# Loads in the order of need, four placing transfers, an up product among the down products, and 28 turns of the identity at the start

## The chip, the cores and the metric

One core of one Trainium2 chip runs the whole program in one launch. The metric is the device time in microseconds. The timed runs of the kernel before took 1170.37 us in the median of three (1169.94 to 1173.51). The engines are named as in the profile: PE is TensorE (PEld its weight loads), ACT ScalarE, DVE VectorE, POOL GpSimd, SP SyncE, which here only issues transfers.

## The reference

Four blocks on x of 4 x 256 tokens by 512 features, each normalised before and after and added to x:

```python
x = x + _layernorm(_L0_attn_ref(_layernorm(x), Wq, Wkv, Wo))     # 32 heads of 16, one key/value head, ALiBi, causal
x = x + _layernorm(_L0_ffn_ref(_layernorm(x), W, bias, A, Bf, coeffs, scales))   # linear layer + 16 adapters of rank 16
x = x + _layernorm(_L1_attn_ref(_layernorm(x), Wq, Wk, Wv, Wo))  # 32 heads of 128, 8 key/value heads, RoPE, causal
x = x + _layernorm(_L1_ffn_ref(_layernorm(x), W_gate, W_up, W_down))   # silu(x @ W_gate.T) * (x @ W_up.T) @ W_down.T, F = 1376
```

All is in float32. The kernel keeps that precision by splitting each operand in a high and a low part and taking three products: high by high, high by low, low by high (`split_product`, lines 200 to 202).

## The kernel before

The tokens are four batches (`NB`) of two tiles (`BT`) of 128 rows. X, all 1024 x 512 of it, stays in SBUF. Each engine has a program of its own, written out in order, and engines meet only at semaphores; so what stands in front of an instruction on its engine delays it, whatever it needs.

**The start.** SyncE loads the identity, the first batch of X, the key/value weights, all of the query weights, the other three batches of X, then the linear layer's weights (`wf`, `a`, `bf`) and `wo` (lines 345 to 353). VectorE normalises the two tiles, TensorE turns them (`pe_xT`), ScalarE and VectorE split them and the weights, and TensorE makes keys and values (`pe_kv`) and then the four query tiles of 128 features, that is 8 heads each (`pe_q`, j = 0 to 3).

**The queries' way.** Each query tile is split in three bfloat16 parts in one of two staging buffers `q_stage[j % 2]`: ScalarE copies the high part (`act_q`), VectorE subtracts (`dve_q`), ScalarE copies the middle part (`act_q_mid`), GpSimd subtracts the low part (`pool_q_lo`). SyncE then stores the tile in DRAM (`send_q`) and reads it back with head features on partitions (`place_q`): seven transfers of 64 KB, one for each block of 16 rows of `q_aug` (the parts 0, 1, 0, 1, 0, 1, 2). Before the loop of batch 0 all four tiles are sent and placed in turn; `act_q` of tile j waits for the store of tile j - 2 to have landed (`q_sent`).

**The first attention's loop.** 64 steps of two heads, 16 steps a batch (`pe_step`, `dve_step`, `act_step`, `pool_step` and SyncE's loop). At step i TensorE makes the scores (`pe_scores`, L956 and L957), VectorE their masked row maxima (`dve_mask`, L763). After two steps the maxima are turned, split and, by SyncE, written into three rows of `q_aug` (`place_max`, L398, three transfers); five steps later TensorE makes the scores again with the maximum in them (`pe_late`, L979), ScalarE takes the exponential, GpSimd its low part, and after three more steps comes the product with the values. Work of the next batch (its turning, keys, queries) and of the last ones (output product, linear layer) is written among the steps. The first steps of batch 0 also have the adapters' merge (`pe_merge`, `dve_gates`). The second batch's tokens are normalised before the loop, and so is the bias row `bias_hl` made, on which TensorE waits (`masks_made`) before its first score. In batches 1 to 3 SyncE sends and places the next batch's tiles at steps 11, 12, 13 and its own last two at steps 1, 2 and 5.

**The last block.** The 11 weight tiles (`FT`) of 128 hidden features each go through `gate_up` for two halves of the tokens (24 products each: 12 gate, 12 up), SiLU on ScalarE, `gated` on VectorE, high part on ScalarE, low part on GpSimd, and `down` for 8 row tiles of tokens. `down` of a tile is made one tile later, and of the last two tiles together at the end: eight row tiles of six products. After each of these VectorE adds it to `acc` and takes the moments (`post_moments`), GpSimd the inverse deviation (`post_inverse`), ScalarE applies it, and X + acc is formed on GpSimd for rows 0 to 4 and on VectorE, after all moments, for rows 5 to 7 (`LAST_SUMS = NT - 3`). SyncE sends the rows in order.

Of the kernel before, what the change touches and what calls it, by code (L numbers as in the profile page):

```python
# [25 lines left out]
P = 128  # L26
# [3 lines left out]
D = 512  # L30
# [19 lines left out]
LAST_SUMS = NT - 3  # L50
# [154 lines left out]
def layer0(nc, dram, bounce, keep, regions, ahead, X, ps, consts):  # L205
# [54 lines left out]
    wq_raw, wq = weight(sb, "wq0", [P, KD, D])  # L260
# [34 lines left out]
    x_in = [sem(f"x_in{n}") for n in ("_first", "_rest")]  # L295
    wq_in, kv_in, wo_in, wf_in, small_in = sems("wq_in kv_in wo_in wf_in small_in")
# [45 lines left out]
    def sync(sp):  # L342
        tiled = lambda name: dram[name].rearrange("(k p) n -> p k n", p=P)
        rows = dram["x"].rearrange("(n p) d -> p n d", p=P)
        sp.dma_start(X[:, 0:BT, :], rows[:, 0:BT, :]).then_inc(x_in[0], 16)
        sp.dma_start(wkv_raw[:, :, :], dram["wkv0"]).then_inc(kv_in, 16)
        sp.dma_start(wq_raw[:, :, :], tiled("wq0")).then_inc(wq_in, 16)
        for b in range(1, NB):
            sp.dma_start(X[:, b * BT:(b + 1) * BT, :], rows[:, b * BT:(b + 1) * BT, :]).then_inc(x_in[1], 16)
        sp.dma_start(wf_raw[:, :, :], tiled("wf0")).then_inc(wf_in, 16)  # L350
        sp.dma_start(a_raw[:, :, :], tiled("a0")).then_inc(wf_in, 16)
        sp.dma_start(bf_raw[:, :, :], tiled("bf0")).then_inc(wf_in, 16)
        sp.dma_start(wo_raw[:, :, :], tiled("wo0")).then_inc(wo_in, 16)
        for j in range(JT):
            send_q(sp, 0, j)
            place_q(sp, 0, j)
        for i in range(END):
# [10 lines left out]
            if 1 <= b < NB and s == 1:  # L368
                send_q(sp, b, 2)
            if 1 <= b < NB and s == 2:  # L370
                send_q(sp, b, 3)
                place_q(sp, b, 2)
            if 1 <= b < NB and s == 5:
                place_q(sp, b, 3)
            ahead["sync"](sp, b, s)

    def send_q(sp, b, j):

        sp.wait_ge(q_lo, b * JT + j + 1)
        if b:  # L380
            sp.wait_ge(q_in[j], 16 * len(Q_PARTS) * b)
        sp.dma_start(bounce[j], q_stage[j % 2][:, :, :]).then_inc(q_sent[j % 2], 16)

    def place_q(sp, b, j):
# [28 lines left out]
    def pool(pl):  # L413
# [4 lines left out]
        for j in range(JT):  # L418
            pool_q_lo(pl, 0, j)
        pool_v(pl, 0)  # L420
        for t in range(BT):
            ln1.inverse(pl, BT + t, minus_half)
        for i in range(END):
            pool_step(pl, i)
# [52 lines left out]
    def pool_step(pl, i):  # L477
# [28 lines left out]
        if 1 <= b < NB and s in (0, 1):  # L506
# [8 lines left out]
    def scalar(act):  # L515
        sync_consts(act)
        act.wait_ge(kv_in, 16)
        act.activation(wkv[0][:, :, :], wkv_raw[:, :, :], ACT.Copy).then_inc(w_hi, 1)
        act.wait_ge(wq_in, 16)
        for j in range(JT):  # L520
            act.activation(wq[0][:, :, j * P:(j + 1) * P], wq_raw[:, :, j * P:(j + 1) * P], ACT.Copy).then_inc(w_hi, 1)
        for t in range(BT):
            act_xT(act, 0, t, t)
        act_kv(act, 0, 2)
        act_k_mid(act, 0)
        for j in range(JT):
            act_q(act, 0, j)
            act_q_mid(act, 0, j)
        act.wait_ge(small_in, 144)
        act.activation(ones[:, :], pair_rows[:, 0:P], ACT.Copy).then_inc(rows_made, 1)  # L530
        act.activation(bias_hi[:, :], bias_raw[:, :], ACT.Copy).then_inc(rows_made, 1)
        for i in range(END):
            act_step(act, i)

# [92 lines left out]
    def act_step(act, i):  # L627
# [26 lines left out]
        if 1 <= b < NB and s == 0:  # L654
            act_q(act, b, 3)
        if 1 <= b < NB and s in (0, 1):
# [29 lines left out]
    def vector(dve):  # L686
        dve.wait_ge(x_in[0], 16)
        for t in range(BT):
            ln1.stats(dve, t, xrow(0, t))
            ln1.moments(dve, t)  # L690
        lo_part(dve, wkv[0][:, :, :], wkv[1][:, :, :], wkv_raw[:, :, :], w_hi, 1, qkv_lo)
        for t in range(BT):
            ln1.apply(dve, t, xrow(0, t), x_tok[:, t, :])
# [3 lines left out]
        for j in range(1, JT):  # L697
            dve_wq(dve, j)
        dve_k(dve, 0, 2)
        dve_k_lo(dve, 0)  # L700
        dve_v(dve, 0)
# [1870 lines left out]
```

## Time and profile before

| | us |
|---|---|
| median of three timed runs | 1170.37 |
| profiled execution, its own time | 1167.12 |
| its span, first to last instruction | 1165.3 |
| PE busy | 1066.3 (92%) |
| DVE busy | 715.8 (61%) |
| ACT busy | 644.0 (55%) |
| POOL busy | 643.3 (55%) |
| mean granted TensorE clock | 0.969 of full speed |

The span is one execution; busy is the time in which an engine had an instruction in it. An engine waits where its next instruction lacks something that another one signals, and the views name that releaser. The average hides the stages: the head (to some 48 us), the first attention (to some 250 us) and the tail have other limits than the rest. Times in the views are microseconds from the span's start; in groups "mean ns of one" is stated where it is in ns.

### The profile page before, as it was taken

To read this page: it belongs to the slowest core of one execution; us is meant where nothing else is said; L and a number is where in the kernel's file an instruction comes from. 1 tells how busy PE (TensorE), PEld (TensorE's weight loads), DVE (VectorE), ACT (ScalarE), POOL (GpSimd) and SP (SyncE) were. 2 spreads that over 40 slices of the span, in tenths; PEclk is the share of its full clock that TensorE was granted. 3 is DMA by queue.
4 is the path that set the end of the run, shared out by engine and by line. 5 is a ranking of instruction groups with operands and counts; after the bars stand their busy time and mean duration, and the time that the engine had idled before them with its cause. 6 is when DMAs were issued, how large, how long until landed. Compare 5 with 4: busy or idle time off the path is not lost. (4 is left out here: it accounts for less than half of the span.)

```text
span 1165.3 us, 23051 instructions
## 1 busy us (share of the span) xinstructions
PE 1066.3 (92%) x7400; PEld 928.3 (80%) x7400; DVE 715.8 (61%) x2245; ACT 644.0 (55%) x1504; POOL 643.3 (55%) x775
## 2 busy tenths in 40 slices
PE   3578897878889999999999999999999998999994
PEld 3356675658779999999999999999999876888883
DVE  3878787864566566665666666565665764444345
ACT  3478777755566666656666575666666554111112
POOL 1589888874456444535544454563455664544435
PEclk9799999969999999999999999999999998999998
DMA  7212222110101011001101010110110001111101
GB/s 261 63 62 77 70 67 61 55 52 4 35 4 55 2 37 55 36 0 54 36 0 54 36 47 7 36 54 0 36 54 2 1 1 55 55 33 49 54 1 73
DMA packets 37417, 50.39 MB, mean 43 GB/s; under 512 B 4947, under 2 KB 26337, under 8 KB 36451
## 3 DMA queue, kind: packets, MB, share of 16 engines
q1 hardware_dynamic: 36736, 49.27, 12.7%
q8 instruction: 34, 0.56, 0.2%
q10 hardware_dynamic: 614, 0.29, 0.1%
q14 instruction: 33, 0.27, 0.1%
HBM read 44.10 MB, written 5.24 MB: 42 GB/s over the span
## 5 line engine op out<-in xcount | busy, mean ns | idle before, releaser
L200 PE MATMUL bank<-XT_hi,w_hi 128*128 128x256 f32 x768 | 219.2, 285 | 0.0
L202 PE MATMUL bank<-XT_hi,w_lo 128*128 128x256 f32 x768 | 217.0, 283 | 0.0
L201 PE MATMUL bank<-XT_lo,w_hi 128*128 128x256 f32 x768 | 215.7, 281 | 0.0
L1720 ACT ACTIVATE prob<-prob,neg_max 128x128 f32<-128x128 f32 (+1 forms) x256 | 113.3, 445 | 59.8 <-DVE neg_max L1907 59.8
L200 PEld LDWEIGHTS bank<-XT_hi,w_hi 128*128 128x128 f32 x768 | 145.5, 189 | 0.0
L201 PEld LDWEIGHTS bank<-XT_lo,w_hi 128*128 128x128 f32 x768 | 145.1, 189 | 0.0
L202 PEld LDWEIGHTS bank<-XT_hi,w_lo 128*128 128x128 f32 x768 | 145.0, 189 | 0.0
L2100 POOL TENSOR_SCALAR prob<-prob,row_inv 128x128 f32<-128x128 f32 (+1 forms) x256 | 138.0, 559 | 1.0 <-DVE row_inv L1915 1.0
L2092 POOL TENSOR_TENSOR q_rot<-q_rot,sin 128x512 f32<-128x512 f32 x64 | 82.8, 1293 | 80.2 <-ACT q_rot L1687 80.2
L452 POOL TENSOR_TENSOR prob_lo<-prob,prob_hi 128x768 f16<-128x768 f32 x64 | 105.5, 1652 | 15.3 <-ACT prob_hi L601 15.3
L200 PE MATMUL bank<-wo_hi,oT_hi 128*128 128x512 f32 x256 | 106.5, 416 | 2.9 <-DVE q_sum L1883 2.2
L1709 ACT ACTIVATE q_hi<-q_sum 128x512 fp32r<-128x512 f32 x64 | 40.5, 633 | 116.2 <-DVE q_sum L1888 116.2
L2088 POOL TENSOR_TENSOR k_rot<-k_rot,sin 128x256 f32<-128x256 f32 x32 | 23.8, 744 | 144.2 <-ACT k_rot L1687 144.2
L202 PE MATMUL bank<-wo_hi,oT_lo 128*128 128x512 f32 x256 | 101.2, 395 | 0.0
L201 PE MATMUL bank<-wo_lo,oT_hi 128*128 128x512 f32 x256 | 100.7, 393 | 0.0
L763 DVE CUSTOM_DVE_ANT_0 scrap<-bank,causal 128x128 bf16<-128x128 f32 (+1 forms) x256 | 77.3, 349 | 15.3 <-PE bank L957 15.2
L1907 DVE CUSTOM_DVE_ANT_0 prob<-bank,causal 128x128 f32<-128x128 f32 (+1 forms) x256 | 76.4, 353 | 7.4 <-PE bank L202 6.3
L2300 ACT ACTIVATE act_gate<-bank 128x512 f32<-128x512 f32 x22 | 13.2, 599 | 118.0 <-PE bank L202 117.9
L2339 DVE TENSOR_TENSOR h<-bank,act_gate 128x512 f32<-128x512 f32 x22 | 15.2, 692 | 102.4 <-PE bank L202 92.9
L200 PE MATMUL bank<-k_hi,q_hi 128*128 128x128 f32 (+1 forms) x256 | 71.6, 280 | 5.3 <-DVE neg_max L1907 3.7
L593 ACT ACTIVATE prob<-bank 128x512 f32<-128x512 f32 (+1 forms) x128 | 57.0, 486 | 32.4 <-PE bank L980 31.6
L200 PE MATMUL bank<-XT_hi,ffn_w_hi 128*128 128x512 f32 x176 | 70.7, 402 | 2.3 <-DVE XT_lo L1294 2.3
(197 smaller groups left out, 3217.9 us busy)
## 6 DMA issues: line engine op xcount, KB each, us to landing
ffn_raw<-in_ffn_w_dram SPq DMA_DIRECT2D x11, 768.0 KB, 4.3
wo_raw<-in_wo_dram SPq DMA_DIRECT2D x8, 1024.0 KB, 4.8
q_aug<-q_bounce SPq DMA_DIRECT2D x112, 64.0 KB, 2.4
w_raw<-in_w_dram SPq DMA_DIRECT2D x7, 1024.0 KB, 5.8
w_raw<-in_w_dram SPq DMA_DIRECT2D x7, 512.0 KB, 4.0
q_bounce<-q_stage SPq DMA_DIRECT2D x16, 192.0 KB, 2.0
X<-in_x_dram SPq DMA_DIRECT2D x4, 512.0 KB, 9.4
out_dram<-X SPq DMA_DIRECT2D x8, 256.0 KB, 2.0
```

The costliest lines, as they stand in the source:

```text
L200: pe.matmul(out, lh, rh, start=first, stop=False)
L201: pe.matmul(out, lh, rl, start=False, stop=False)
L202: return pe.matmul(out, ll, rh, start=False, stop=last)
L452: pl.tensor_tensor(prob_lo[:, p % 4, :], prob[:, p % 3, :], prob_hi[:, p % 4, :], ALU.subtract).then_inc(lo_out, 1)
L593: act.activation(prob[:, p % 3, cols], ps[bank][:, 0:width], ACT.Exp, scale=SC0).then_inc(done, 1)
L763: dve.tensor_tensor_reduce(scrap[:, x, c0:c1], ps[x][:, c0:c1], causal[:, 2 * P - (c1 - c0):2 * P], -1.0, 3e38, ALU.add, ALU.min, neg_max[ ...
L1709: act.activation(q[b % 2][0][:, 2 * p:2 * p + 2, :], q_sum[:, :, :], ACT.Copy).then_inc(q_hi, 1)
L1720: act.activation(prob[:, h, c0:c1], prob[:, h, c0:c1], ACT.Exp, bias=neg_max[:, h, qb:qb + 1], scale=-1.0, accum_out=row_sum[:, h, qb:qb + ...
L1907: dve.tensor_tensor_reduce(prob[:, h, c0:c1], ps[BS[h % 2]][:, c0:c1], causal[:, 2 * P - (c1 - c0):2 * P], -SC1, 3e38, ALU.add, ALU.min, n ...
L2088: pl.tensor_tensor(k_rot[:, :], k_rot[:, :], sin[:, :], ALU.mult).then_inc(k_sin, 1)
L2092: pl.tensor_tensor(q_rot[:, :, :], q_rot[:, :, :], over_pair(sin), ALU.mult).then_inc(q_sin, 1)
L2100: pl.tensor_scalar(prob[:, h, c0:c1], prob[:, h, c0:c1], row_inv[:, h, qb:qb + 1], 1.0, ALU.mult, ALU.mult)\
```

## The change

Five edits.

1. **Loads by need.** X's first batch is loaded in two tiles, then the key/value weights and the query weights of tile 0, then the other three tiles' and batch 1 of X, the linear layer's weights; then tile 0 of the queries is sent and placed, `wo` loaded, tile 1 sent and placed, and batches 2 and 3 of X loaded. Query tiles 2 and 3 are sent and placed in the loop of batch 0 as in the others.
2. **Four placing transfers.** The weight columns are laid out so that a tile's partitions are feature by head, and the DRAM buffer is part by partition; two blocks of 16 rows are then one run of 32 rows: three transfers of 128 KB and one of 64 KB, each row 4 KB without a gap. The store writes runs of 512 bytes.
3. **The order at the start** on each engine follows: the first query tile ahead of the keys; query tiles 2 and 3 end in the loop; batch 1 is normalised among it; the bias row is made in step 1, and TensorE waits for it only at its first use.
4. **28 turns of the identity** on TensorE into an unused bank before the first tokens.
5. **The last weight tile.** Of the second half of the tokens the gate product is made, then the down products of rows 0 and 1, then its up product, then rows 2 to 7; `gate`, `high`, `gated` and the additions follow that order; and one row's sum goes from GpSimd to VectorE (`LAST_SUMS = NT - 4`).

```diff
-LAST_SUMS = NT - 3
+LAST_SUMS = NT - 4
...
-        sp.dma_start(X[:, 0:BT, :], rows[:, 0:BT, :]).then_inc(x_in[0], 16)
-        sp.dma_start(wkv_raw[:, :, :], dram["wkv0"]).then_inc(kv_in, 16)
-        sp.dma_start(wq_raw[:, :, :], tiled("wq0")).then_inc(wq_in, 16)
-        for b in range(1, NB):
-            sp.dma_start(X[:, b * BT:(b + 1) * BT, :], rows[:, b * BT:(b + 1) * BT, :]).then_inc(x_in[1], 16)
+        for t in range(BT):
+            sp.dma_start(xrow(0, t), rows[:, t, :]).then_inc(x_in[t], 16)
+        sp.dma_start(wkv_raw[:, :, :], dram["wkv0"]).then_inc(kv_q0_in, 16)
+        sp.dma_start(wq_raw[:, 0, :, :], dram["wq0"][0]).then_inc(kv_q0_in, 16)
+        sp.dma_start(wq_raw[:, 1:JT, :, :], dram["wq0"][1:JT].rearrange("j p k n -> p j k n")).then_inc(q_x1_in, 16)
+        sp.dma_start(X[:, BT:2 * BT, :], rows[:, BT:2 * BT, :]).then_inc(q_x1_in, 16)
...
+        send_q(sp, 0, 0)
+        place_q(sp, 0, 0)
         sp.dma_start(wo_raw[:, :, :], tiled("wo0")).then_inc(wo_in, 16)
-        for j in range(JT):
-            send_q(sp, 0, j)
-            place_q(sp, 0, j)
+        send_q(sp, 0, 1)
+        place_q(sp, 0, 1)
+        for b in range(2, NB):
+            sp.dma_start(X[:, b * BT:(b + 1) * BT, :], rows[:, b * BT:(b + 1) * BT, :]).then_inc(x_in[2], 16)
...
-        parts = bounce[j].rearrange("(h d) s q -> s d h q", d=HD0)
-        for slot, part in enumerate(Q_PARTS):
-            sp.dma_start(q_aug[slot * HD0:(slot + 1) * HD0, 8 * j:8 * j + 8, :], parts[part]).then_inc(q_in[j], 16)
+        rows = bounce[j].rearrange("s (d h) q -> (s d) (h q)", d=HD0)
+        heads = slice(8 * j, 8 * j + 8)
+        for slot in range(0, 6, 2):
+            sp.dma_start(q_aug[slot * HD0:(slot + 2) * HD0, heads, :], rows[0:2 * HD0, :]).then_inc(q_in[j], 16)
+        sp.dma_start(q_aug[6 * HD0:ROWS, heads, :], rows[2 * HD0:3 * HD0, :]).then_inc(q_in[j], 16)
...
     def scalar(act):
         sync_consts(act)
-        act.wait_ge(kv_in, 16)
+        act.wait_ge(kv_q0_in, 32)
         act.activation(wkv[0][:, :, :], wkv_raw[:, :, :], ACT.Copy).then_inc(w_hi, 1)
...
+        act_wq(act, 0)
         for t in range(BT):
             act_xT(act, 0, t, t)
+        act_wq(act, 1)
+        act_q(act, 0, 0)
+        act_wq(act, 2)
+        act_q_mid(act, 0, 0)
+        act_wq(act, 3)
         act_kv(act, 0, 2)
         act_k_mid(act, 0)
...
+        act_q(act, 0, 1)
+        act_q_mid(act, 0, 1)
...
     def tensor(pe):
         pe.wait_ge(consts_in, 16)
+        for n in range(28):
+            pe.transpose(ps[3][:, 0:P], ident[:, :], ident[:, :])
         for t in range(BT):
             pe_xT(pe, 0, t, t)
+        pe.wait_ge(xT_lo, BT)
+        pe_q(pe, 0, 0)
         pe.wait_ge(qkv_lo, 1)
         pe_kv(pe, 0, 2)
-        pe_q(pe, 0, 0)
+        pe_q(pe, 0, 1)
         pe_v(pe, 0)
...
-        pe.wait_ge(masks_made, 1)
...
+        def ending(pe, f, n):
+            pair = lambda rows: down(pe, (f - 1, f), f - 1, 1 - n, rows)
+            gate_up(pe, f, n, 0)
+            gate_up(pe, f, n, 1, (0,))
+            pair(range(0, 2))
+            gate_up(pe, f, n, 1, (1,))
+            pair(range(2, NT))
...
-            for c in range(C):
-                gated(dve, f, c)
-            if not ends(f):
-                add(f - 1)
+            gated(dve, f, 0)
+            if ends(f):
+                add(f - 1, range(0, 2))
+            gated(dve, f, 1)
+            add(f - 1, range(2 if ends(f) else 0, NT))
```

## Rows read from the trace of the kernel before

**Rows 1.** Busy time by stretch: us, busy (x count) per engine, PE clock, DMA, GB/s.
```profile
9.00:15.00 6.00, 2.12 (x9) 1.57 (x10) 2.86 (x6) 3.15 (x6) 0.37 (x2) 1.00 1.06 387
...
32.00:48.00 16.00, 8.54 (x43) 4.55 (x43) 14.54 (x63) 1.98 (x5) 6.43 (x13) 0.69 0.33 99
```

**Rows 2.** Waits of the first 33 us: us in total, times, longest.
```profile
ACT q_stage L564 <- DMA q_bounce<-q_stage: 5.6, 2, 4.0
```

**Rows 3.** Timeline, 22 to 50 us: start, us, operation [idle before <- releaser].
```profile
32.52 0.27 PE L956 MATMUL bank<-k_aug,q_aug 115*128 115x128 bf16 x1 [8.21 <-DVE bias_hl L706]
...
36.90 0.28 DVE L763 CUSTOM_DVE_ANT_0 scrap<-bank,causal 128x128 bf16<-128x128 f32 x1
...
47.29 0.38 PE L979 MATMUL bank<-q_aug,k_aug 118*128 118x512 bf16 x1
```

**Rows 4.** Timeline of SyncE's queue, 0 to 150 us.
```profile
22.30 0.35 SPq L382 DMA_DIRECT2D q_bounce<-q_stage  x1
24.18 3.17 SPq L391 DMA_DIRECT2D q_aug<-q_bounce  x7
...
43.85 24.32 SPq L398 DMA_DIRECT2D q_aug<-nm_rows  x15
...
70.21 3.16 SPq L391 DMA_DIRECT2D q_aug<-q_bounce  x7
73.42 2.55 SPq L398 DMA_DIRECT2D q_aug<-nm_rows  x3
```

**Rows 5.** Transfers issued from 0 to 60 us: count, KB each, median us to landing.
```profile
q_aug<-q_bounce SPq DMA_DIRECT2D x28, 64.0 KB, 2.3
...
wo_raw<-in_wo_dram SPq DMA_DIRECT2D x1, 1024.0 KB, 12.7
q_bounce<-q_stage SPq DMA_DIRECT2D x4, 192.0 KB, 2.1
...
ident_sb<-in_ident_dram SPq DMA_DIRECT2D x1, 64.0 KB, 4.4
```

**Rows 6.** Timeline, 0 to 22 us.
```profile
9.21 2.00 PE L912 MATMUL bank<-ident_sb,x_tok 128*128 128x128 f32 x8 [9.21 <-DVE x_tok L193]
...
10.75 2.19 ACT L521 ACTIVATE wq_hi<-wq_raw 128x512 fp32r<-128x512 f32 x4 [3.58 <-DMA wq_raw<-in_wq_dram]
...
14.89 0.42 PE L200 MATMUL bank<-xT_hi,wkv_hi 128*48 128x256 f32 x1 [3.67 <-DVE xT_lo L684]
...
17.69 0.38 ACT L544 ACTIVATE vT<-bank 16x256 f32<-16x256 f32 x1 [3.78 <-PE bank L202]
...
18.05 0.28 PE L200 MATMUL bank<-xT_hi,wq_hi 128*128 128x256 f32 x1
...
20.22 0.38 ACT L564 ACTIVATE q_stage<-bank 128x256 bf16<-128x256 f32 x1
```

**Rows 7.** TensorE's timeline in the loop, 60 to 100 us.
```profile
77.07 0.39 PE L979 MATMUL bank<-q_aug,k_aug 118*128 118x512 bf16 x1 [1.95 <-DMA q_aug<-nm_rows]
```

**Rows 8.** VectorE's timeline, 1120 to 1166 us.
```profile
1139.11 0.69 DVE L2339 TENSOR_TENSOR h<-bank,act_gate 128x512 f32<-128x512 f32 x1 [4.88 <-PE bank L202]
1140.45 0.69 DVE L2363 TENSOR_TENSOR acc<-acc,bank 128x512 f32<-128x512 f32 x1 [0.65 <-PE bank L202]
...
1153.05 0.69 DVE L2363 TENSOR_TENSOR acc<-acc,bank 128x512 f32<-128x512 f32 x1
```

**Rows 9.** GpSimd's timeline, 1120 to 1166 us.
```profile
1140.54 1.30 POOL L2398 TENSOR_TENSOR h_lo<-h,h_hi 128x512 fp32r<-128x512 f32 x1 [1.80 <-ACT h_hi L2304]
...
1150.58 1.27 POOL L1252 TENSOR_TENSOR X<-X,acc 128x512 f32<-128x512 f32 x1
...
1152.68 1.27 POOL L1252 TENSOR_TENSOR X<-X,acc 128x512 f32<-128x512 f32 x1
...
1157.87 2.93 POOL L1252 TENSOR_TENSOR X<-X,acc 128x512 f32<-128x512 f32 x2
```

**Rows 10.** SyncE's queue, 1120 to 1166 us.
```profile
1151.88 10.75 SPq L2530 DMA_DIRECT2D out_dram<-X  x8
```

More of the change, by code:

```diff
@@ L367, in sync @@
                 place_q(sp, b + 1, 1)
-            if 1 <= b < NB and s == 1:
+            if within(b) and s == 1:
                 send_q(sp, b, 2)
-            if 1 <= b < NB and s == 2:
+            if within(b) and s == 2:
                 send_q(sp, b, 3)
                 place_q(sp, b, 2)
-            if 1 <= b < NB and s == 5:
+            if within(b) and s == 5:
                 place_q(sp, b, 3)
@@ L505, in pool_step @@
             pool_q_lo(pl, b + 1, s - 10)
-        if 1 <= b < NB and s in (0, 1):
+        if within(b) and s in (0, 1):
             pool_q_lo(pl, b, 2 + s)
@@ L653, in act_step @@
             act_q(act, b + 1, 2)
-        if 1 <= b < NB and s == 0:
+        if within(b) and s == 0:
             act_q(act, b, 3)
-        if 1 <= b < NB and s in (0, 1):
+        if within(b) and s in (0, 1):
             act_q_mid(act, b, 2 + s)
@@ L852, in dve_step @@
             dve_q(dve, b + 1, 2)
-        if 1 <= b < NB and s == 0:
+        if within(b) and s == 0:
             dve_q(dve, b, 3)
@@ L872, in dve_step @@
             dve_gates(dve)
+        if b == 0 and s == 1:
+            dve_bias(dve)
     def dve_stats(dve, b, s):
@@ L880, in dve_stats @@
             t = (s - 3) // 4
+            if b == 0 and t == 0:
+                dve.wait_ge(x_in[2], 16 * (NB - 2))
             ln1.stats(dve, (b + 2) * BT + t, xrow(b + 2, t))
@@ L1037, in pe_ffn @@
             pe.wait_ge(x1T_lo, b * BT + t + 1)
+            if b == 0 and t == 0:
+                pe.wait_ge(masks_made, 1)
             pe.matmul(ps[6 + t][:, :], ones[:, :], bias_hl[:, :], start=True, stop=False)
@@ L2241, in sync, with gate_up @@
         sp.dma_start(raw[(FT - 1) % 2][:, :], dram["ffn_w"][FT - 1]).then_inc(raw_in[(FT - 1) % 2], 16)
-    def gate_up(pe, f, n, c):
+    def gate_up(pe, f, n, c, halves=(0, 1)):
         slot = slot_of(f, c)
         pe.wait_ge(gu_lo, f + 1)
-        for up, done in ((0, gate_done), (1, up_done)):
+        for up in halves:
+            done = (gate_done, up_done)[up]
             if past(turn_of(f, c), 2):
@@ L2253, in gate_up, with down @@
             last.then_inc(done, 1)
-    def down(pe, tiles, f, n):
-        for t in range(NT):
+    def down(pe, tiles, f, n, rows=range(NT)):
+        for t in rows:
             c, ts = t // (NT // C), slice(t % (NT // C) * P, (t % (NT // C) + 1) * P)
@@ L2323, in step @@
         def step(f, n):
-            for c in range(C):
-                gate(act, f, c)
-            for c in range(C):
-                high(act, f, n, c)
+            gate(act, f, 0)
+            if ends(f):
+                high(act, f, n, 0)
+            gate(act, f, 1)
+            if not ends(f):
+                high(act, f, n, 0)
+            high(act, f, n, 1)
         over_tiles(act, step)
@@ L2368, in add @@
                     stream.post_moments(dve, 1, t)
-            if isinstance(f, int) and f == FT - 2:
-                for t in range(LAST_SUMS, NT):
-                    stream.add(dve, 1, t)
         add(0)
         over_tiles(dve, step)
-        add(FT - 2)
+        for t in range(LAST_SUMS, NT):
+            stream.add(dve, 1, t)
     def split(pl, f, n, cols, hi, lo, used, count):
```

96 lines of the change are left out of this document (49 added, 47 removed).

## Prediction

> **What bounds the kernel now.** I read the profile by stage. The page shows the whole: TensorE busy for 92% of a span of 1165.3 us, the throttle's clock low only near the start. So nothing in the long middle can give time unless TensorE stands still there; the change touches the start, the transfers of the first attention, and the end. First the busy time by stretch: DMA runs at 387 GB/s at 9 to 15 us, and from 32 to 48 TensorE is busy 8.5 of 16 us, at a mean granted clock of 0.69, while VectorE is busy 14.5 [rows 1]. Then the waits of the first 33 us: ScalarE's copy of a query tile waited twice, 5.6 us in all, for the previous tile's transfer to DRAM to land, because there are two staging buffers [rows 2]. The timeline shows what that leads to: the first scores started at 32.52, released by the bias row (`bias_hl`), which stood behind all four query tiles; the first mask only at 36.90, and the first `pe_late` (L979), where the full rate begins, at 47.29 [rows 3]. SyncE's queue shows the ladder: store at 22.30, seven placing transfers in 3.17 us, next store, and the first three key-maximum transfers at 43.85 [rows 4]. So the path to 47.29 is: first query tile, store, place, next tile, ..., masks, maxima. Behind it TensorE, VectorE, ScalarE and GpSimd are all closely coupled, so I count a shift of the first `pe_late` one for one.
>
> **The head.** Terms first. A store lands 2.1 us after issue, a placing transfer 2.3 us, the identity 4.4 us [rows 5]. Seven placings issue in 3.17 us, 0.45 each, so four take 1.8 [rows 4]. They carry the same bytes (448 KB) in runs eight times as long; stores now write runs of 512 bytes instead of 1536. For a store no row shows that form: placings that read 512-byte runs land in 2.3, so I keep 2.0 to 2.1; the far end is the slowest landing of this pair, the forecast of a rival below.
>
> The identity, issued at 0.74, lands at 5.1, and the 28 turns start. Eight turns took 2.00 us at 9.21 [rows 6], 0.22 apart once the drain of the last is taken off. 28 at that pace end at 11.3; all at half of it would end at 8.2. The products of 256 columns took 0.41 us at 14.89 and 0.28 at 18.05 [rows 6]: the lower and the upper of the clock's two levels (1.2 and 2.4 GHz), the rise falling inside an unbroken run of products. I take 10.3 to 10.7, a rise somewhere within the turns. The first tokens are normalised before that (9.2 now, less with a half-size load), so the turns delay their turning by about 1.3 us, and repay it: the token turns then take 0.9, and the twelve products of a query tile 1.5 instead of 2.6. The tiles' splits, no longer behind four weight copies (2.19 us at 10.75 [rows 6]), need 0.6 on ScalarE and 0.7 on VectorE, so the first query product starts at 12.7 and its tile is done at 14.5. It was 19.1, because the key product came first at 14.89.
>
> From ScalarE's copy of that tile to its store is 20.22 to 22.30, 2.1 us [rows 4, 6]. One weight copy of 0.55 stands between now, beside VectorE's share. Store at 16.7, landed 18.7, four placings issued by 20.5, landed 22.4. Then `wo` is issued, 1 MB: 2.7 us at 387 GB/s, from about 21.5 to 24.2. The second tile follows on ScalarE after two weight copies (1.1) and the key copies and splits (17.69 to 20.22, 2.5 [rows 6]): copied at 19.1, store issued at 21.2, but behind `wo` in the rings; it lands at 26.0. ScalarE's copy of the fourth tile needs that landing, and VectorE now has that tile's rest (0.4) ahead of its first mask. First mask at 27.0 instead of 36.90.
>
> From first mask to `pe_late` were 10.4 us; the bias row (0.7) is moved in among them: 38.1. SyncE's side: placings of tile 1 to 27.8, two loads of X to 28.7 (1 MB, moved by 32.2), stores of tiles 2 and 3 behind them, landed 33.3, four placings to 35.1. Only then the three key-maximum transfers, 0.64 each, to 37.0, plus the 1.5 us that they took from their end to 47.29: 38.5. I take this, the later one. The wait that was `bias_hl` becomes the landing of the second store, and SyncE's order is late next. Gain 47.3 - 38.5 = 8.8 us. Edits costed at nothing: the wait for X of batches 2 and 3 at step 3 (landed 33.5, VectorE there at 35), weights of the linear layer (issued before the first store, needed at 28), bias row (needed in batch 2), the normalisation of batch 1 (fills VectorE while it waits for the store). Were that cover gone, the last would cost 2.6 us. Bounds for the head: 6 and 13.
>
> **The loop.** Three times `pe_late` stood still for key maxima because SyncE was issuing seven placings ahead of them; the first is 1.95 us, at 77.07 [rows 7]: the placings of 70.21 ran 3.16 us and the maxima followed at 73.42 [rows 4]. Three issues fewer free 1.35. With 1.1 to 1.35 in each of three places it is 3.8 at most, nothing at least (TensorE may wait for VectorE instead). I take 2.5, two thirds.
>
> **The end.** Before, the last up product released `gated` at 1139.11 and the first pair of down products its addition at 1140.45, 1.34 us for six products [rows 8]. After, rows 0 and 1 come twelve products ahead of the second up product: VectorE adds them at 1137.7 and 1139.5, in time it spent waiting; `gated` comes 2.8 later, at 1141.9, and row 2 is ready at 1143.2, as before. Five rows later, at 1.75 to 1.80 each, row 7's addition starts at 1152.1 instead of 1153.05. That is 0.9. TensorE does the same products, and the halves of `h` they need are ready: `h_lo` of the second half, ready at 1141.8 now [rows 9], is ready at 1144.6, half a microsecond ahead of its first product at 1145.1. If that cover fails it is a stall of under 1 us. It holds back GpSimd's first inverse until 1144.6 (it was 1142.3). GpSimd then needs 2.1 for an inverse and an addition (1150.58 to 1152.68 [rows 9]), four of them until 1154.3, three more inverses until 1157.0. Now it ended with two additions, 2.93 us from 1157.87, to 1160.80 [rows 9]; these are VectorE's now. ScalarE's last apply to 1157.8, VectorE's last addition to 1158.6. SyncE had four of eight results to send after 1160.80, 10.75 us over all [rows 10]; it has one, which takes 2.5 instead of 4.5. End at 1161.1 instead of 1165.3; I take 4.0, bounds 2.5 and 5.
>
> **Sum.** 8.8 + 2.5 + 4.0 = 15.3 us, against the profiled execution: span 1165.3 to 1150.0, its time 1167.1 to 1151.8. The median shown, 1170.37, is 3.25 above that execution; I subtract from the median: **1155 us**.
>
> **Rivals.**
>
> (1) The turns don't raise the clock. They then end at 11.3, the token turns at 13.1, and the first query tile, its products at 0.41 us, at 16.8: 2.3 later than forecast, carried down the ladder. 13.0 gained, 1157.4. For: eight turns at 9.21 ran at the lower level and were followed by products at the same [rows 6]. Against: they were few, and followed by 3.7 us of idling; no row shows a long run of turns. The Trainium skill, TensorE: Matmul & The Clock Gate, section PE-mode transpose, says that the upper level doesn't engage in transpose mode, as it isn't counted as busy time the same way; by that this rival holds, and no row here shows it.
>
> (2) The second store isn't held by `wo`. It lands at 23.2, first mask 24.2, maxima landed 35.7: 18.1 gained, 1152.3. For: rings may drain unequally. Against: loads landed in their order, `wo` last, 12.7 us after issue [rows 5].
>
> (3) Stores in short runs land late, by 1.9 each (as much again); three are in the ladder: 5.7 lost, 9.6 gained, 1160.8.
>
> (4) Slower. The placing transfer has 32 rows of 4 KB instead of 128 runs; were it given to one DMA engine, 387 / 16 = 24 GB/s, a query tile's 448 KB would take 18.5 us, four of them 74 us a batch against about 47 now, and the key maxima stand behind them: over 80 us lost in four batches, about 1250. It decides once a tile's drain exceeds the 5 us that it takes now, that is under four engines. Against: transfers of 16 rows land in 2.3 us, seven in flight [rows 5].
>
> (5) The change moves nothing: what the head gains is awaited elsewhere in batch 0, and the end is bound by the last transfer: 1169.
>
> **Chances.** Forecast 0.48, (1) 0.22, (2) 0.12, (3) 0.10, (4) 0.03, (5) 0.05. A measurement tells about 0.3%, 3.5 us, from no change: faster 0.92, same 0.05, slower 0.03. Range 1149 to 1161: it holds the forecast with its bounds and rivals (1) to (3).
>
> **What would show it.** L979 first at 38.5 (36 to 41) and its releaser the key-maximum transfer; first store at 16.7; a second store landing about 5 us after issue, with ScalarE waiting for it; products of the first query tile of 0.28 us (0.41 means rival 1); the three stalls at L979 shorter by about 1.3; four results sent by 1156, the last addition VectorE's. Wrong would be a first `pe_late` earlier than 36, or a loop from it to the second attention that has grown by more than 2 us.

## The result and the profile after

The changed kernel took 1158.22 us in the median of four runs (1157.73 to 1159.56), the kernel before 1171.94 beside it: ratio 0.9883, interval 0.9857 to 0.9909, so 13.7 us less. Once more, in the last comparison (`e12_changed_again`, six runs), it took 1158.11, ratio 0.9893 (0.9874 to 0.9913). The forecast of 1155 was 3.2 low, inside its range.

The two traces show only 9.4 of it (spans 1165.3 and 1155.9): the traced execution of before was itself 3.3 to 4.8 us faster than the medians of its kernel. I take the traces first. A late product is one of TensorE's second scores (`pe_late`), with the maximum in them; the first of them ends the head.

The changed kernel's head, timeline of TensorE (columns as in [rows 3]):

```profile
4.80 5.03 PE L919 MATMUL bank<-ident_sb 128*128 128x128 f32 x28 [4.80 <-DMA ident_sb<-in_ident_dram]
9.66 1.04 PE L937 MATMUL bank<-ident_sb,x_tok 128*128 128x128 f32 x8
...
12.50 0.28 PE L201 MATMUL bank<-xT_lo,wq_hi 128*128 128x256 f32 x1
...
41.02 0.61 PE L1004 MATMUL bank<-q_aug,k_aug 118*128 118x512 bf16 x1 [0.65 <-DMA q_aug<-nm_rows]
```

The eight turns of the tokens take 1.04 us where they took 2.00, and the products of the first query tile 0.28 [rows 6]: the upper of the clock's levels, behind 28 turns. I read the level from these durations: the views give a granted clock of 1.00 for 7 to 15 us in the kernel before, in this one and in the one without turns below. The first late product is at 41.02 instead of 47.29 [rows 3], 6.27 us earlier. SyncE's queue shows what it waits for (against [rows 4]):

```profile
16.20 0.37 SPq L386 DMA_DIRECT2D q_bounce<-q_stage  x1
18.27 1.27 SPq L396 DMA_DIRECT2D q_aug<-q_bounce  x3
19.58 0.42 SPq L397 DMA_DIRECT2D q_aug<-q_bounce  x1
20.05 0.43 SPq L356 DMA_DIRECT2D wo_raw<-in_wo_dram  x1
20.85 0.38 SPq L386 DMA_DIRECT2D q_bounce<-q_stage  x1
26.72 1.26 SPq L396 DMA_DIRECT2D q_aug<-q_bounce  x3
28.02 0.42 SPq L397 DMA_DIRECT2D q_aug<-q_bounce  x1
28.48 1.16 SPq L360 DMA_DIRECT2D X<-in_x_dram  x2
29.68 1.00 SPq L386 DMA_DIRECT2D q_bounce<-q_stage  x2
34.89 2.28 SPq L396 DMA_DIRECT2D q_aug<-q_bounce  x3
37.22 0.42 SPq L397 DMA_DIRECT2D q_aug<-q_bounce  x1
37.69 5.90 SPq L404 DMA_DIRECT2D q_aug<-nm_rows  x6
```

One placing is three transfers and one, 1.7 us. The second store leaves at 20.85, behind `wo`, and the queue goes on only at 26.72, as ScalarE does:

```profile
26.78 0.38 ACT L578 ACTIVATE q_stage<-bank 128x256 bf16<-128x256 f32 x1 [6.11 <-DMA q_bounce<-q_stage]
```

The first key-maximum transfer starts at 37.69, behind the third placing. (A placing is the set of transfers that brings one query tile back into `q_aug`.)

The loop and the long middle. I mark the start of the second attention by GpSimd's first rotation of keys between 350 and 400 us. Behind it the kernels with the new ending but without the further edits of `e3` and `e7` (experiments below) take 796.8 to 797.0 us; the two traces with the old ending take 800.05 and 799.00. GpSimd's timeline of before:

```profile
365.25 0.74 POOL L2088 TENSOR_TENSOR k_rot<-k_rot,sin 128x256 f32<-128x256 f32 x1
```

and of after:

```profile
359.06 0.73 POOL L2115 TENSOR_TENSOR k_rot<-k_rot,sin 128x256 f32<-128x256 f32 x1
```

6.19 us earlier: against the trace of before, the loop has kept the head's gain and added nothing. The stalls did get shorter. Of 1.95 us at 77.07 [rows 7], 1.13 at 82.73 and 1.97 at 179.86, the first and third are left, with 1.21 and 1.30, beside two new ones of 0.23 and 0.24:

```profile
71.55 0.39 PE L1004 MATMUL bank<-q_aug,k_aug 118*128 118x512 bf16 x1 [1.21 <-DMA q_aug<-nm_rows]
...
166.43 0.39 PE L1004 MATMUL bank<-q_aug,k_aug 118*128 118x512 bf16 x1 [1.30 <-DMA q_aug<-nm_rows]
```

But the lead over the trace of before, 6.3 us at the first late product, is 4.8 at the fifth, 6.8 at the 13th, 4.9 at the 18th and 6.5 at the 64th. Between the 17th and the 18th TensorE ran at the lower level for two microseconds and more, where it had the upper one before (columns as in [rows 1]; the changed kernel, then before):

```profile
88.00:90.00 2.00, 2.00 (x21) 1.74 (x20) 1.58 (x10) 1.39 (x3) 2.00 (x3) 0.50 0.00 0
```

```profile
94.00:96.00 2.00, 2.00 (x29) 1.95 (x28) 1.97 (x11) 1.73 (x4) 2.00 (x4) 1.00 0.00 0
```

The end, from that mark: 800.05 us before, 796.84 after, 3.2 less. VectorE (against [rows 8]):

```profile
1135.68 0.69 DVE L2380 TENSOR_TENSOR h<-bank,act_gate 128x512 f32<-128x512 f32 x1 [0.66 <-PE bank L202]
...
1140.23 0.18 DVE L164 BATCH_NORM_AGGREGATE post_mv<-post_six 128x2 f32<-128x6 f32 x1 [1.81 <-ACT acc L186]
...
1147.84 0.69 DVE L2405 TENSOR_TENSOR acc<-acc,bank 128x512 f32<-128x512 f32 x1
...
1152.81 0.69 DVE L1279 TENSOR_TENSOR X<-X,acc 128x512 f32<-128x512 f32 x1 [1.01 <-ACT acc L186]
```

The last addition is VectorE's, as planned, but a wait of 1.81 us stands at row 2's moments. GpSimd shows its cause:

```profile
1137.11 1.29 POOL L2437 TENSOR_TENSOR h_lo<-h,h_hi 128x512 fp32r<-128x512 f32 x1 [7.06 <-ACT h_hi L2342]
1138.36 0.55 POOL L176 TENSOR_TENSOR post_rstd<-post_var_eps,minus_half 128x1 f32<-128x1 f32 x1
...
1150.08 0.92 POOL L176 TENSOR_TENSOR post_rstd<-post_var_eps,minus_half 128x1 f32<-128x1 f32 x1 [0.53 <-DVE post_var_eps L168]
1151.10 0.83 POOL L179 TENSOR_SCALAR post_shift<-post_mv,post_rstd 128x1 f32<-128x1 f32 x1
```

The norm has two slots, so row 2's moments need row 0 applied; its inverse stood behind `h_lo`, at 1138.36.

### The profile page after: what moved, and what is told of

The parts are those of the page before. It is cut to its first block and busy times, and to the rows that moved or that the text cites. A ratio compares the mean times of both kernels' runs of the same rounds, so it can differ in the third digit from the quotient of the medians.

```text
span 1155.9 us, 23062 instructions
## 1 busy us (share of the span) xinstructions
PE 1072.7 (93%) x7428; PEld 933.5 (81%) x7428; DVE 716.4 (62%) x2246; ACT 643.7 (56%) x1504; POOL 640.8 (55%) x774
```

## The experiments

My first theory after the result: the head is set by SyncE's order, the loop takes back a part of any gain by where the clock falls, and the ending by GpSimd's queue. The first four kernels are the changed one with one thing altered; `e1` to `e12` are the labels by which the text names them.

**Without the turns (`e1`).**

```diff
-        for n in range(28):
-            pe.transpose(ps[3][:, 0:P], ident[:, :], ident[:, :])
```

> The changed kernel without the 28 turns of the identity. Theory: the turns raised TensorE's clock (they took 5.03 us for 28, so some ran at the upper level) and that is worth up to 2 us on the way to the first query store. Without them the token turns and the first query products run at the lower level (0.41 us a product of 256 columns instead of 0.28), but the tokens are turned at once, at 7.9 instead of 9.7: the first store comes at 16.2 +- 0.7, the first pe_late within 1 us of 41.0, the time within 2 us of the changed kernel's. Rival (my prediction's arithmetic): the products cost 1.1 us more and the turns had cost 1.3 of delay, so nothing is left. Rival that the turns matter: first store 1 us or more later, first pe_late 2 us or more later, 1160 or more.

1157.12 us (1156.16 to 1159.97), ratio 0.9889 (0.987 to 0.9908): as the changed kernel. TensorE of this run:

```profile
7.88 2.02 PE L935 MATMUL bank<-ident_sb,x_tok 128*128 128x128 f32 x8 [7.88 <-DVE x_tok L193]
...
11.69 0.41 PE L201 MATMUL bank<-xT_lo,wq_hi 128*128 128x256 f32 x1
```

The lower level, which the turns had lifted. But without them everything starts earlier by what they occupy: first query product at 11.31 instead of 12.27, first store issued at 16.47 instead of 16.20, and `wo` holds the second one either way (issued at 21.15 and 20.85). The turns raise the clock, but no gain from it shows: in the second trace of the changed kernel (`e12`) the first store leaves at 16.74, so 16.47 lies between two executions of one program, and the time is the same.

**The second store ahead of `wo` (`e2`).**

```diff
-        sp.dma_start(wo_raw[:, :, :], tiled("wo0")).then_inc(wo_in, 16)
         send_q(sp, 0, 1)
+        sp.dma_start(wo_raw[:, :, :], tiled("wo0")).then_inc(wo_in, 16)
         place_q(sp, 0, 1)
```

> The changed kernel with the store of query tile 1 issued ahead of the load of wo instead of behind it. Theory: the second store landed 5.9 us after its issue (20.85 to 26.7) because it queued behind 1 MB of wo in the same rings; ahead of it it lands in 2.1, at 23.0, the first mask comes at 23.8 instead of 27.5, and the first pe_late 2 to 3.5 us earlier than 41.0 (SyncE's order after it takes the rest): 1155.5. Rival: the store itself is slow, because it writes runs of 512 bytes: it still lands 5 us after issue and nothing moves.

1157.64 us (1156.6 to 1158.3), ratio 0.9887 (0.987 to 0.9903). The store lands at once, as SyncE's queue and TensorE show in turn:

```profile
21.04 0.38 SPq L386 DMA_DIRECT2D q_bounce<-q_stage  x1
21.47 0.48 SPq L357 DMA_DIRECT2D wo_raw<-in_wo_dram  x1
23.25 1.25 SPq L396 DMA_DIRECT2D q_aug<-q_bounce  x3
```

```profile
38.10 0.61 PE L1004 MATMUL bank<-q_aug,k_aug 118*128 118x512 bf16 x1 [2.24 <-DMA q_aug<-nm_rows]
```

So the prediction's mechanism (held by `wo`) is right, and it costs 2.9 us at the first late product. Against before, the gain is 9.9 us by the 13th late product, but 5.7 from the 18th on. In between TensorE waited 1.63 us for key maxima (at 85.75), and its granted clock was 0.50 to 0.51 from 84 to 90 us. The 1155.5 that I had expected was not reached.

**GpSimd's inverses ahead of the low part of the second half (`e3`).**

```diff
-        step(FT - 1, (FT - 1) % 2, False)
+        low(pl, FT - 1, (FT - 1) % 2, 0)
+        for t in range(2):
+            stream.post_inverse(pl, 1, t)
+        low(pl, FT - 1, (FT - 1) % 2, 1)
```

> The changed kernel with GpSimd's inverse of rows 0 and 1 placed ahead of the low part of the second half of h in the last weight tile. Theory: in the changed kernel VectorE stood 1.8 us at row 2's moments (1138.4 to 1140.2), because the moments have two slots and row 0's apply had not read its slot; the apply waited for GpSimd's inverse, which stood behind h_lo. With the inverses first the stall goes, the last moments come 1.8 us earlier, and the end 1.5 to 2.5 us earlier: 1156.2. Rival: GpSimd's four pairs of inverse and addition (2.1 us each) set the end, not VectorE; then the end moves by under 1 us.

1154.92 us (1149.98 to 1159.42), ratio 0.9852 (0.9826 to 0.9879). VectorE at the same place:

```profile
1141.93 0.18 DVE L164 BATCH_NORM_AGGREGATE post_mv<-post_six 128x2 f32<-128x6 f32 x1
```

The wait is gone (row 2's line carries none), and the way from the mark to the end is 795.03 instead of 796.84: 1.8 us, the wait's own size. Yet the profiled run, its slowest, has a span of 1157.6, longer than the changed kernel's: its first attention, the same code, was 3.5 us slower.

**Turns in TensorE's waits (`e4`).** Forty, ten, four, five and seven turns of the identity ahead of steps 1 to 5.

```diff
+        for n in range({1: 40, 2: 10, 3: 4, 4: 5, 5: 7}.get(i, 0)):
+            pe.transpose(ps[3][:, 0:P], ident[:, :], ident[:, :])
```

> The changed kernel with turns of the identity in TensorE's waits of the first steps too: 40 ahead of the scores of step 1, then 10, 4, 5 and 7 ahead of steps 2 to 5, into a bank that is not in use yet. Theory: between the first pe_late and the fifth the changed kernel gave back 1.5 us of what it had gained (6.3 to 4.8), because TensorE stood at the lower clock level from 25 to 36 and again from 39 to 46 us, through a merge (3.5 us for four products instead of 1.9) and the keys of batch 1. With the waits filled the clock stays up: the merge of step 2 takes 1.9, first pe_late 1 to 2 us earlier, fifth at 51 instead of 53.8: 2 to 3 us in all, 1155.7. Rival: the waits are not what brings the clock down, or VectorE sets the pace there anyway: under 1 us.

1157.44 us (1154.14 to 1158.6), ratio 0.988 (0.986 to 0.99). Busy time by stretch (columns as in [rows 1]), this kernel and then the changed one:

```profile
24.00:32.00 8.00, 5.82 (x50) 4.90 (x48) 4.62 (x21) 2.74 (x6) 2.53 (x3) 1.00 0.68 209
32.00:40.00 8.00, 5.82 (x38) 3.83 (x38) 7.90 (x39) 0.60 (x1) 2.46 (x4) 1.00 0.54 174
40.00:48.00 8.00, 6.32 (x41) 3.99 (x41) 4.12 (x23) 5.98 (x13) 3.85 (x5) 1.00 0.22 61
48.00:56.00 8.00, 6.94 (x63) 5.83 (x64) 6.07 (x34) 5.51 (x11) 7.28 (x8) 0.79 0.01 2
```

```profile
24.00:32.00 8.00, 2.45 (x12) 1.31 (x13) 4.76 (x21) 2.74 (x6) 2.52 (x3) 0.59 0.67 219
32.00:40.00 8.00, 5.63 (x22) 2.60 (x22) 6.87 (x33) 0.60 (x1) 1.57 (x4) 0.71 0.51 157
40.00:48.00 8.00, 7.36 (x33) 4.81 (x33) 3.85 (x25) 4.88 (x10) 4.16 (x4) 0.63 0.20 58
48.00:56.00 8.00, 6.99 (x74) 5.51 (x73) 7.31 (x38) 6.73 (x14) 6.64 (x8) 1.00 0.02 4
```

The clock can be held at 1.00 through the whole start. It buys 1.7 us at the second late product and nothing at the fifth (53.80 against 53.79): the clock is lower at 48 to 56 us instead, 0.79 against 1.00. The rival, under 1 us, holds.

**The ending alone (`e5`)**, on the kernel before: the functions of the last layer from the changed kernel, `LAST_SUMS = NT - 4`, all else old.

> The kernel before with nothing but the ending of the changed kernel (up product among the down products, VectorE's rows added early, four final additions on VectorE). Its head and first attention are those of the kernel before. First theory, parts that add up: the ending is worth 3.2 us, what the two traces show between the last weight tile and the end (spans 9.4 apart, 6.2 of it already there ahead of the tail), so about 1167.3 against 1170.5, with the 1.8 us wait of VectorE at row 2's moments in the trace. Rival, the ending is worth the 4.0 us of the prediction and VectorE's wait belongs to something else: 1166.5 and no such wait. Second rival, the ending is worth nothing by itself since the last GpSimd inverse sets it: 1170.5. In addition: if the loop of the first attention varies from run to run by where the clock falls, its 64th late product lies 1 to 4 us from that of the kernel before (by the records of this run), though the code up to there is the same; if it does not vary, they agree within 0.3 us.

1166.5 us (1162.33 to 1170.15, 12 runs) against 1168.36: ratio 0.998 (0.9966 to 0.9994), that is 0.7 to 4.0 us. From the mark to the end 796.96, as in the changed kernel, with the same wait of 1.81 at row 2's moments: 3.1 us by the trace, as the first theory had it, and independent of the head. But up to the mark the code is that of before, and it reached it 2.6 us later (367.84). At the first late product it was 0.8 earlier; at the 17th:

```profile
94.55 0.39 PE L979 MATMUL bank<-q_aug,k_aug 118*128 118x512 bf16 x1 [1.65 <-DMA q_aug<-nm_rows]
```

A wait of 1.65 us that the trace of before has not. The placing at 86.23 took SyncE 4.24 us instead of 3.16, the key maxima came later, and the granted clock averaged 0.72 at 94 to 100 us, where before has 1.00.

**Seven placings again (`e6`)**, in the changed kernel, same order and layout.

```diff
-        for slot in range(0, 6, 2):
-            sp.dma_start(q_aug[slot * HD0:(slot + 2) * HD0, heads, :], rows[0:2 * HD0, :]).then_inc(q_in[j], 16)
-        sp.dma_start(q_aug[6 * HD0:ROWS, heads, :], rows[2 * HD0:3 * HD0, :]).then_inc(q_in[j], 16)
+        for slot, part in enumerate((0, 1, 0, 1, 0, 1, 2)):
+            sp.dma_start(q_aug[slot * HD0:(slot + 1) * HD0, heads, :], rows[part * HD0:(part + 1) * HD0, :]).then_inc(q_in[j], 16)
```

> The changed kernel with seven placing transfers of 16 rows instead of four (three of 32 rows and one of 16); order, layout in DRAM and everything else unchanged. First theory, as the prediction has it: each placing takes SyncE three issues more, 3 x 0.42 = 1.3 us, so the load of wo and the second store leave 1.3 us later (22.1 instead of 20.85) and the first late product stands at 42.3 instead of 41.0; inside the loop the longer issue stands ahead of the key-max transfers and brings back the second stall; in all 1159.5 to 1160.5. Rival, SyncE's issues are covered throughout and only the order of the head counted: 1158.2, as the changed kernel. Second rival, narrow placings land so much later that the start moves by over 2 us: over 1161.

1165.34 us (1159.98 to 1167.99, 12 runs), ratio 0.996 (0.9945 to 0.9976). Three more issues per tile cost 0.0077 of the time against the changed kernel's 0.9883, 9.0 us, uncertain by 3 to 4, as two ratios with their intervals are subtracted; against `e12`'s 0.9893 it is 7.8. I had expected 1.3 to 2.3. The second rival has the size (over 1161, over 2 us at the start) but not the cause: the placings land in 2.2 us here, in 2.6 in the changed kernel. SyncE's queue:

```profile
28.60 3.10 SPq L396 DMA_DIRECT2D q_aug<-q_bounce  x7
...
38.05 3.69 SPq L396 DMA_DIRECT2D q_aug<-q_bounce  x7
41.79 4.29 SPq L403 DMA_DIRECT2D q_aug<-nm_rows  x6
```

Three placings stand in one row ahead of the first key maxima (41.79, not 37.69), and the first late product is at 45.13, 4.1 later. I had counted one of them. In this execution the turns took longer (see the last section) and the first store left at 17.40, not 16.20; beside `e7`, whose turns were as slow (17.26), the first late product is 3.7 later, near three times the 1.3 of a placing's longer issue. The rest comes in the loop, with both stalls of before back (1.12 and 1.15 us) and one of 2.10 at the 17th late product.

**Three additions on GpSimd (`e7`)**, with the inverses of `e3`: `LAST_SUMS = NT - 5`, five rows on VectorE.

> The changed kernel with GpSimd's inverses of rows 0 and 1 ahead of the low part of the second half (as e3_inverse_first), and GpSimd adding three rows at the end instead of four, VectorE five instead of four. Theory: VectorE's moments wait for GpSimd's queue (two slots of the norm). e3 took the 1.8 us wait away (first acc addition to the end of the last addition 22.05 us in the changed kernel, 20.27 in e3); one addition of 1.3 us less on GpSimd takes away the two waits of 0.34 and 0.38 as well: 19.6 us here, 1155.7 by the median against 1158.2. Rival, VectorE's own five additions (0.63 each) are then the bound and give it back: 20.3 us, 1156.4. Head and first attention are those of the changed kernel: how far its 64th late product lies from that of the changed kernel shows the variation of the loop alone.

1154.67 us (1152.24 to 1158.64), ratio 0.9874 (0.9854 to 0.9895). From the mark to the end 795.28 us, no better than `e3`'s 795.03: the rival holds, VectorE's fifth addition gives back the small waits. This head had the slow turns, and its mark is at 361.52.

**All together (`e8`)**: `e7`, the store ahead of `wo`, turns in the waits (here 30, 8, 4, 5 and 7).

> e7_three_sums with the second store ahead of the load of wo (e2_store_first) and turns of the identity in TensorE's waits of the first five steps (e4). First theory, what is won at the start is lost in steps 14 to 17 or wherever the clock falls: the start (first late product at about 38) is 3 us earlier than in the changed kernel, and the time is that of e7, about 1155.7. Rival, start and clock add up: 2 to 3 us below e7, about 1153.

1155.73 us (1151.86 to 1157.15), ratio 0.988 (0.9859 to 0.99). First late product 39.23, mark 358.56, span 1153.9, the shortest of all traces, but by the times it can't be told from `e7` or `e3`. By the times the first theory held. The traces don't decide it: beside the changed kernel the start's 1.8 us is 0.5 at the mark, beside `e7` its 2.2 us is 3.0 there.

**Four placings alone (`e9`)**, in the kernel before, with the layout they need.

> The kernel before with nothing but the four placing transfers (and the layout of the query weights and of the DRAM buffer that they need); order of the loads, of the head and the ending as before. First theory, SyncE's issues are a serial path of their own, whatever the order of the head: putting the seven back into the changed kernel cost 4.1 us at the first late product and 3 to 5 more in the loop, so four alone save 3 x 1.3 = 3.9 us or more in the ladder (first late product at 43.4 instead of 47.29, at 42.1 if the fourth placing counts too) and some 3 in the loop: about 1161.5 against 1168.4. Rival, the two parts need each other: with the old order the ladder is set by ScalarE's waits for landings and the bias row, four placings then give only the stalls of the loop, 1.1 to 1.35 each: 1166.

1163.8 us (1159.57 to 1168.3, 10 runs) against 1170.14, ratio 0.9956 (0.9938 to 0.9974). SyncE and TensorE:

```profile
37.53 1.23 SPq L392 DMA_DIRECT2D q_aug<-q_bounce  x3
38.80 0.42 SPq L393 DMA_DIRECT2D q_aug<-q_bounce  x1
42.69 15.06 SPq L400 DMA_DIRECT2D q_aug<-nm_rows  x9
```

```profile
37.09 0.29 PE L958 MATMUL bank<-k_aug,q_aug 115*128 115x128 bf16 x1 [4.27 <-DVE neg_max L765]
...
48.08 0.63 PE L981 MATMUL bank<-q_aug,k_aug 118*128 118x512 bf16 x1
```

The time lies between the two expectations, the first late product is the rival's. SyncE stands ready 3.5 us before it has anything to send, and the first late product is no earlier (no releaser: TensorE comes to it through its own queue). In the old order masks and scores set the head; four placings shorten only the loop. Both edits are needed for 41.0: the changed kernel with seven placings 45.1, new placings alone 48.1. Of the 4.5 us by which this trace is shorter than that of before, only 1.7 is there at the 64th late product (247.94 against 249.63). Another 1.8 comes from there to the mark (361.80), with no placing left to send, and 1.0 behind the mark, in code that is the same: in 296 to 308 us the granted clock was 1.00, in the same stretch of before (298 to 310) 0.86. So of 3.45 at the mark about half can't be credited to the placings.

**Two placings (`e10`)**, in the changed kernel: the six slots by one transfer that reads its source three times.

```diff
-        for slot in range(0, 6, 2):
-            sp.dma_start(q_aug[slot * HD0:(slot + 2) * HD0, heads, :], rows[0:2 * HD0, :]).then_inc(q_in[j], 16)
+        pair = rows[0:2 * HD0, :]
+        thrice = type(pair)(tensor=pair.tensor, offset=pair.offset, ap=[[0, 3]] + list(pair.ap))
+        sp.dma_start(q_aug[0:6 * HD0, heads, :], thrice).then_inc(q_in[j], 16)
```

> The changed kernel with a tile placed by two transfers instead of four: one of 96 rows that reads the high and middle rows three times (a stride of zero), one of 16. Same bytes. First theory, the number of issues is what counts: 2 x 0.42 less for each placing, three of them ahead of the first key maxima, so first late product at 38.5 instead of 41.0 and the time 2.5 to 4 below the changed kernel's. Rival, at four the other engines already set the pace, or the loop gives it back: the first late product earlier, but the time within 1 us of the changed kernel's. Second rival, one long transfer is spread over fewer DMA engines or lands later than three: first late product over 41, and slower.

1194.67 us (1192.72 to 1201.21), ratio 1.0221 (1.0194 to 1.0248): 25 us slower than before. Placings issued at 82.19 and 85.92; stretches behind them (columns as in [rows 1]), and TensorE:

```profile
88.00:90.00 2.00, 0.46 (x5) 0.19 (x3) 0.97 (x5) 0.38 (x1) 1.62 (x2) 1.00 0.22 71
90.00:92.00 2.00, 0.00 (x0) 0.00 (x0) 0.00 (x0) 0.00 (x0) 0.00 (x0) 1.00 0.20 78
92.00:94.00 2.00, 1.45 (x8) 0.93 (x9) 0.27 (x3) 0.59 (x1) 0.00 (x0) 0.59 0.19 80
```

```profile
92.55 0.61 PE L1005 MATMUL bank<-q_aug,k_aug 118*128 118x512 bf16 x1 [4.09 <-DMA q_aug<-nm_rows]
```

All four computing engines stand still from 90 to 92 us while the DMA engines are 0.20 busy, a little over three of sixteen, at 78 GB/s (24 each, the prediction's figure for one). The key maxima wait behind; the first late product is at 57.65, after a wait of 7.70, and so it is the expectation's second rival that holds. The Trainium skill, DMA: Bandwidth & Descriptors, section Rules for kernel authors, says that an outermost dimension below 16, such as a zero-stride repeat of c copies, confines a transfer to at most c engines; with c = 3 the trace agrees. This is the prediction's fourth rival, in another kernel: it put the turning point under four engines.

**Two placings in the combination (`e11`).**

> e8_together (second store ahead of wo, turns in TensorE's waits, GpSimd's inverses first and three of its additions) with the two placing transfers of e10. If the parts add up: the 2.5 of the ending as in e7, and 2.5 or more from the placings: 1151 to 1152 by a kernel before of 1168.4. Rival, VectorE and TensorE set the loop and nothing is left to gain there: as e7 and e8, 1155.

1192.12 us (1189.21 to 1193.65), ratio 1.019 (1.017 to 1.021); neither theory, the same drain on three engines.

**The changed kernel again (`e12`).**

> The changed kernel once more, unaltered, beside e9 to e11 on the same chip. It says how far two profiled executions of one program lie apart within the first attention: by the theory that the place where the clock falls and SyncE's transfers drain differently from run to run, up to 2 to 4 us at the 64th late product with the head equal to 0.5 us; by the rival that the differences seen between kernels with the same loop were made by their edits, under 0.3 us. Time 1157 to 1159.

1158.11 us (1155.95 to 1160.76), ratio 0.9893 (0.9874 to 0.9913). First late product 40.82, 64th 243.00 (before: 41.02, 243.14), but between them it lay 1.6 us ahead from the 18th to the 30th. Mark 359.80. At the point that I had named, the 64th late product, the two lie 0.14 apart: by its own number the rival holds, not the theory's 2 to 4 us. But they part by up to 1.6 us on the way and by 0.7 at the mark. Between either of them and `e3` or `e7`, the same code up to there, it is 1.7 to 3.5 at the mark, so the same code can differ by more than the one kernel traced twice shows.

The numbers side by side; mark is the second attention's first rotation, "from mark" the rest of the span:

| kernel | ratio | first late product | mark | from mark |
|---|---|---|---|---|
| before | 1 | 47.29 | 365.25 | 800.05 |
| changed | 0.9883 | 41.02 | 359.06 | 796.84 |
| changed again | 0.9893 | 40.82 | 359.80 | 797.00 |
| no turns | 0.9889 | 40.50 | 359.16 | 796.84 |
| store first | 0.9887 | 38.10 | 359.59 | 796.91 |
| inverse first | 0.9852 | 41.87 | 362.57 | 795.03 |
| turns in waits | 0.9880 | 41.24 | 359.27 | 796.93 |
| three sums | 0.9874 | 41.43 | 361.52 | 795.28 |
| together | 0.9880 | 39.23 | 358.56 | 795.34 |
| before + ending | 0.9980 | 46.46 | 367.84 | 796.96 |
| before + four placings | 0.9956 | 48.08 | 361.80 | 799.00 |
| changed, seven placings | 0.9960 | 45.13 | 368.26 | 796.84 |

No variant beats the changed kernel by its time for certain: the intervals overlap. `e3`'s 1.8 us at the end is seen in the trace, three times (`e3`, `e7`, `e8`).

## Why the prediction was right, and where not

The forecast, faster by an amount that measures, with its range, was right. By its steps, against the traced execution: 15.3 us forecast, 9.4 traced; the missing 5.9 is 2.5 in the head, 2.6 in the loop, 0.8 at the end.

- **The head, 8.8 forecast, 6.3 measured.** Right: the first store at 16.7 (16.20), the second one held by `wo` until 26.0 (26.7, ScalarE waiting 6.11), first mask 27.0 (27.54), the key maxima as the releaser. Mis-sized were two terms of SyncE's ladder: the two stores behind X land at 34.9, not 33.3, and the third placing then took 2.75 us to issue instead of 1.8. Together 2.5, all of 38.5 against 41.02, which lies at the edge of the 36 to 41 given. (In `e12` the placing took 1.7 and the stores landed at 35.74, for the same sum.)
- **One for one.** That a shift of the first `pe_late` counts one for one failed. The shift is 9.2 us in `e2` and 5.7 at the mark; in `e9` it is 0.8 the other way, and the mark is 3.45 earlier. What takes it back isn't isolated: it goes with stretches of lower granted clock, and `e4`, which removed one of them, got another.
- **The loop, 2.5 forecast, none traced** (6.27 at its start, 6.19 at the mark). The size of the stalls was right: the three are 2.5 us shorter together. The step that failed is that this reaches the end of the loop: 1.5 us of lead is lost from the first to the fifth late product and 2.0 from the 13th to the 18th. With seven placings in the same order the stalls return, and the mark is 5.7 to 9.2 later than in the four traces with four. But one pair of traces doesn't give the size: from the first late product to the mark the executions with seven placings took 318.0, 321.4 (`e5`) and 323.1 (`e6`), those with four and the changed head 318.0, 319.0 (`e12`), 320.7 (`e3`) and 320.1 (`e7`). The trace of before was the best of the first three. The means differ by 1.4; up to the 64th late product `e9` is 2.5 shorter than before (199.9 against 202.3), beside `e5`'s 205.6.
- **What the placings are worth** was the step most off. The prediction gave their shorter issue a share in the loop and one placing in the head. Alone they are worth 0.0044 of the time, 5.1 us (3.0 to 7.3); taken out of the changed kernel, 9.0, give or take 3 to 4. The ending alone is 2.3 (0.7 to 4.0), so of 13.7 there remain 2.4 to 6.3 for the new order of the head with its turns. That is a remainder with all these errors in it: no run has the new order alone in the kernel before.
- **The end, 4.0 forecast, 3.2 measured.** The time from VectorE's first product `h` of the last weight tile to the end is 31.8 us before and 31.7 in `e9`, 28.6 to 28.7 in the changed kernel, `e12` and `e5`. The step that failed is row 7's addition: forecast 0.9 earlier, it starts at 1147.84, which is 1.0 later once the 6.2 brought along are taken off 1153.05 [rows 8]; the wait of 1.81 at row 2 accounts for it. The prediction had seen that `h_lo` holds back GpSimd's first inverse, and did not follow who waits for that. `e3` takes the wait away and gains 1.8.
- **Rival 1** (the turns don't raise the clock) is out: 28 turns in 5.03 us and eight in 1.04 behind them. The rule of the Trainium skill that I set beside it, TensorE: Matmul & The Clock Gate, section PE-mode transpose, disagrees with this trace, and the measurement decides. Its price, 2.3 us, for turns that delay and don't raise the clock, no run tests: `e1` leaves out the delay as well, and shows that the turns aren't needed at all. Rival 2 (the second store not held) is what `e2` made; it gained 2.9 at the first late product, as priced, and nothing in the time. Rival 3 (stores land late) is out, they landed in 2.2 us. Rival 4 (a placing on few DMA engines) is out for this change and was made by `e10`.

Open: the medians differ by 12.0 to 13.7, the traces by 9.4. That the traced execution of before was a fast one accounts for it in size (`e5`, the same code up to the mark, reached it 2.6 later), but no trace shows a slow execution of before. So it is in part luck that the forecast is only 3.2 us off: the steps gave 5.9 us too much, and the medians hold 4.3 us of gain that the two traces don't show.

## What to carry to other kernels

A queue of small transfers is a serial path: count every issue that stands ahead of the one the critical engine needs, over all tiles, and merge transfers, but look at the outermost dimension, since a repeat of three left the DMA engines 0.20 busy, about three of sixteen, with 384 KB to move. A stall taken away at the start need not arrive at the end, so put the mark behind the whole coupled loop and profile one program twice before splitting 2 us among causes. When a step holds back an engine, follow its next users through the slots they share, not only the step itself.

## What the runs showed of the hardware

- The 28 turns took from 4.70 to 6.17 us in ten executions; the eight turns behind took 1.04 in nine of them (in `e11` they came in two groups of four). Without turns the eight took 2.02, so the level rose within the 28, and by the spread not always at the same place. In `e7`, 6.16 us:

```profile
4.72 6.16 PE L919 MATMUL bank<-ident_sb 128*128 128x128 f32 x28 [4.72 <-DMA ident_sb<-in_ident_dram]
```

- VectorE's gate products, two in 0.88 us in `e9`, took 1.85 in the changed kernel (28.90), where GpSimd's subtraction of `wo` ran at 28.81. At the end GpSimd's last inverse took 0.92 and 0.83 instead of 0.55 and 0.27, beside VectorE's additions.
- The same issues took SyncE different times in the same place of the same code: the seven transfers of a placing 3.16 us (before) or 4.24 (`e5`), three 1.25 (`e12`) or 2.28 (changed kernel).
